# Clearing the semaphores of finished stages inside later stages, on GpSimd, in place of clearing blocks between stages

**Trace summary.** How to read it: one execution, slowest core, us unless ns; L and a number is a source line. 1 busy time by engine, 2 the same in 40 slices (tenths; PEclk the granted TensorE clock), 3 DMA queues, 4 the chain that set the end, 5 groups by cost and what they waited for, 6 DMA issues and landing times. The chain is left out here.

```text
span 3473.8 us, 51187 instructions
## 1 busy us (share of the span) xinstructions
PE 2485.0 (72%) x12468; PEld 1984.6 (57%) x12469; DVE 1594.9 (46%) x3496; ACT 1320.6 (38%) x2875; POOL 1894.3 (55%) x2005
## 2 busy tenths in 40 slices
PE   5366666666666437999608888887888878649993
PEld 4244444444444336888507676776767744437772
DVE  5366666666666750111284444444444454621115
ACT  5444444444443324444343323233233224624441
POOL 0577777777775272222117777777777710553331
PEclk9687888887888558999859999999999989769996
DMA  5455555555453352222365555555555410432227
GB/s 154 132 141 146 139 140 146 139 141 145 139 140 93 110 209 88 84 78 83 121 192 160 159 152 159 153 158 158 152 159 158 145 31 2 145 128 86 88 85 252
DMA packets 319925, 459.47 MB, mean 132 GB/s; under 512 B 56729, under 2 KB 213962, under 8 KB 319498
## 3 DMA queue, kind: packets, MB, share of 16 engines
q0 software_dynamic: 94560, 261.75, 25.4%
q1 hardware_dynamic: 212888, 180.18, 17.5%
q10 hardware_dynamic: 12276, 15.62, 1.3%
HBM read 376.96 MB, written 80.39 MB: 132 GB/s over the span
## 5 line engine op out<-in xcount | busy, mean ns | idle before, releaser
L604 POOL DMA_INDIRECT room<-h_table,src_idx x784 | 747.6, 954 | 351.5 <-issue 238.6
L2182 POOL DMA_INDIRECT em_msg<-xn_table,src_idx x784 | 748.4, 955 | 337.7 <-issue 337.7
L1109 PE MATMUL at_ps<-room,at_member 128*128 128x264 f32 x1568 | 489.7, 466 | 70.3 <-DVE room L965 65.3
L2258 PE MATMUL em_pse<-em_We,em_attr_t 128*128 128x256 f32 x1552 | 397.5, 414 | 159.5 <-DVE em_msg L2206 159.5
L2206 DVE TENSOR_TENSOR em_msg<-em_pse,em_msg 128x1024 f32<-128x1024 f32 x196 | 230.8, 1219 | 550.9 <-DMA em_msg<-xn_table,src_idx 550.9
L2311 ACT ACTIVATE em_msg<-em_msg 128x1024 f32<-128x1024 f32 x196 | 207.2, 1057 | 684.5 <-DVE em_msg L2206 677.2
L2258 PEld LDWEIGHTS em_pse<-em_We,em_attr_t 128*128 128x128 f32 x1552 | 312.6, 206 | 228.5 <-DVE em_msg L2206 170.2
L1109 PEld LDWEIGHTS at_ps<-room,at_member 128*128 128x128 f32 x1568 | 337.7, 227 | 151.0 <-DVE room L965 83.8
L2265 PE MATMUL em_psa<-em_msg,em_member 128*128 128x256 f32 x1584 | 359.7, 380 | 3.3 <-DVE acc L2216 3.3
L2265 PEld LDWEIGHTS em_psa<-em_msg,em_member 128*128 128x128 f32 x1584 | 302.1, 191 | 45.1 <-DVE acc L2216 3.7
L1814 POOL DMA_INDIRECT y_table<-room,m0e_dest x104 | 99.7, 959 | 297.3 <-DVE room L1834 290.9
(11 more groups left out here) (403 smaller groups left out, 3820.8 us busy)
## 6 DMA issues: line engine op xcount, KB each, us to landing
em_attr<-in_edge_attr_dram SPq DMA_DIRECT2D x97, 512.0 KB, 4.2
room<-x_sorted SPq DMA_DIRECT2D x105, 258.0 KB, 2.7
at_dst_row<-dst_flat SPq DMA_DIRECT2D x98, 256.0 KB, 4.0
room<-h_table,src_idx POOLq DMA_INDIRECT x784
at_resets<-reset_flat SPq DMA_DIRECT2D x784, 8.0 KB
em_msg<-xn_table,src_idx POOLq DMA_INDIRECT x784, 2.8
room<-in_x_dram SPq DMA_DIRECT2D x12, 896.0 KB, 10.1
cn_rows<-y_table SPq DMA_DIRECT2D x5, 1792.0 KB, 10.2
```

The lines of the kernel that those rows point to most:

```text
L604: pool.indirect_dma_start(msg[:, s, j, :], None, mem.h_table[:, :], bass.IndirectOffsetOnAxis(ap=mem.src_idx[:, c:c + 1].bitcast(u32), axi ...
L1109: ins = nc.tensor.matmul(sums[which], member[which][:, j, :], msg[:, s, c, :], start=(j == 0), stop=(j == CB - 1))
L2182: pool.indirect_dma_start(msg[:, s, j, :], None, mem.xn_table[:, :], bass.IndirectOffsetOnAxis(ap=mem.src_idx[:, c:c + 1].bitcast(u32), ax ...
L2258: ins = nc.tensor.matmul(ps_e[h][:, j, :], attr_t[:, s % 2, c * P:(c + 1) * P], We[:, :], start=True, stop=True)
```

**Starting point.**

| what | value |
|---|---|
| median of three timed runs | 3478.21 us (3478.12 to 3484.82) |
| time of the profiled execution | 3475.57 us |
| its span, first to last instruction | 3473.8 us |
| mean granted share of the TensorE clock | 0.864 |
| busy: PE, DVE, ACT, POOL | 72%, 46%, 38%, 55% of the span |

**Task.**

```python
edge_index = jnp.stack([src, dst])
x = x + _L0_gnn_ref(_layernorm(x), edge_index, ...)      # attention over the edges of each node
x = x + _L0_ffn_ref(_layernorm(x)[None], ...)[0]         # 2 of 8 experts, gelu, 256-512-256
x = x + _L1_gnn_ref(_layernorm(x), edge_index, edge_attr_128, ...)
x = x + _L1_ffn_ref(_layernorm(x)[None], ...)[0]         # 2 of 6 experts, relu, three layers of 256

def _L0_gnn_ref(...):
    e = leaky_relu(a_src[src] + a_dst[dst]); alpha = softmax of e over the edges of a node
    out = segment_sum(h[src] * alpha, dst) + bias; return relu(out)

def _L1_gnn_ref(...):
    msg = relu(x[src] + edge_attr @ W_edge + b_edge)
    h = (1.0 + eps) * x + segment_sum(msg, dst)
    h = relu(h @ W1 + b1) @ W2 + b2; return relu(batchnorm(h))
```

**Modification.** Semaphores are listed by the number of the stage that took them. `clear_earlier`, called by GpSimd inside a stage, clears those of all stages up to a given one that are still listed. There is no clearing block any more. Stage numbers go up by one at the head of each stage function.

```diff
 def new_semaphore(nc, mem, ctx, name):
     s = ctx.enter_context(nc.semaphore(name))
-    mem.used.append(s)
+    mem.used.setdefault(mem.stage, []).append(s)
     return s

-def clear_semaphores(nc, mem):
-
-    with nc.Block(no_gpsimd_drain=True) as block:
-        @block.gpsimd
-        def _(pool):
-            for s in mem.used:
-                pool.sem_clear(s)
-    mem.used = []
+def clear_earlier(eng, mem, last):
+
+    for name in [n for n in mem.used if n <= last]:
+        for s in mem.used.pop(name):
+            eng.sem_clear(s)
...
@@ phase_attention, end of GpSimd's program, behind the last gather
                     gather_rows(pool, mem, msg, landed, k, j)
+            clear_earlier(pool, mem, mem.stage - 1)
@@ phase_combine_norm and phase_node_hidden, which had no GpSimd program
+        @block.gpsimd
+        def _(pool):
+            clear_earlier(pool, mem, mem.stage - 1)
@@ build, at all three places
-        clear_semaphores(nc, mem)
```

More of the change, by code:

```diff
@@ L121, in phase_front @@
 def phase_front(nc, mem, a):
+    mem.stage += 1
     WN = MSG + HEADS
@@ L2493, in build @@
         mem.tick = top.enter_context(nc.semaphore("tick"))
-        mem.used, mem.top = [], top
+        mem.used, mem.stage, mem.top = {}, 0, top
         dr = lambda n, s, d=fp32: nc.dram_tensor(n, s, d, kind="Internal").ap()
```

**Outcome.** Change in run time: -0.53%.

The changed kernel took 3463.89 us in the median of six runs (3460.71 to 3468.78), the kernel before 3482.15 us in six runs beside them (3478.12 to 3490.22). The ratio is 0.9947, with a 95% interval from 0.9936 to 0.9957: faster, by more than the 0.2% that can be told. The time lies inside the range of the prediction, 1.5 us from the number. The difference does not fit as well: 18 us by these medians, 12.8 forecast, and the profiled executions differ by 11.6 us (spans 3473.8 and 3462.2). Whether all of it is, the experiments had to find.

A forecast was written before the change was run, and what follows sets the result against it. No one engine bounds the whole program; three stretches with all engines still lie on its path. Their 6.34 + 4.56 + 1.92 = 12.82 us, with clears and clock at nothing, come off 3478.21: 3465.4 us, range 3458 to 3474.

The forecast's parts named there:

- The three pauses go in full: At three joints between stages, removing the clearing blocks saves 6.34, 4.56 and 1.92 us, 12.82 us in all.
- The clears inside stages cost nothing: 215 GpSimd clears in seven lots, 14.4 us at 67 ns each, hide in idle time and are set at nothing.
- The estimate of the cover: GpSimd idle time around each lot of clears; tightest 17.8 and 14.5 us in the experts stages, at most 15% used.
- the plan load: In the first experts stage, a GpSimd load queued behind the clears with the first scatter; no time taken off for it.
- the lot in attention: 53 clears, 3.6 us, expected right behind the last gather at 1102, with 35.8 us of cover before the stage ends.
- The fetch of code behind the first pause: Rival, 7%: the first pause hides instruction fetch, costing 0.2 to 6.34 us; at the upper bound the gain is 6.5 us.
- The clock: TensorE's granted clock in both experts stages shifts against the program: 2 us of either sign, taken as nothing, 3 us spread.
- The time itself: Whole kernel: forecast median 3465.4 us, from 3478.21 less 12.82, 0.37% less.

The follow-up runs named there:

- the pauses put back: Changed kernel, its 215 clears kept, plus three blocks clearing one unused semaphore 91, 68 and 27 times: 3483.33 us, ratio 1.0003 to the kernel before.
- the third alone: Changed kernel with only the pause between node hidden and second route put back, 27 clears of an unused semaphore: 3475.55 us, ratio 0.9969 to the kernel before.
- first and second alone: Changed kernel with the first and second pauses put back and the third left out: 3479.58 us, ratio 0.9985 to the kernel before.
- clears x10: Changed kernel with each clear in the two experts stages issued ten times, 370 and 290 clears: 3479.10 us, ratio 0.9980 to the kernel before.
- empty blocks: Changed kernel with three blocks that each clear one unused semaphore once: 3467.92 us, ratio 0.9964 to the kernel before.

**Why the prediction was right, point by point.**

**The three pauses go in full.** Right. They were 12.8 us with nothing under way in them, the same 6.34, 4.56 and 1.92 us in a second profile of the kernel before, and the joints after show 0.1 us. Put back, they take the whole gain away.

**The clears inside stages cost nothing.** Right, by the steps given: the pace is the same as in the pauses, the first scatters still wait for VectorE, and with the pauses put back the 215 clears leave no trace in the time, within 5 us. The estimate of the cover holds to about 2 us, the plan load that the prediction named and did not take off: at ten times the clears the first scatters are late and 13.6 us of stage length appear. Attention needs a second look, since it took 1010.3 and 1010.5 us in the two profiles of the kernel before and 1010.1 to 1017.4 in the twelve with 53 clears in it. It goes with the granted clock of its last 40 us, in which the clears are over: 1010.1 to 1012.7 us at 0.87 to 0.91 (both profiles before, four with the clears), 1012.9 to 1014.2 at 0.83, 1016.8 and 1017.4 at 0.76. So no price of the clears is seen there, but two profiles before are few. One detail was wrong: the lot in attention was expected right behind the last gather, at 1102. It ran from 1089.1 to 1092.8, in the middle of the gathers (below).

**The fetch of code behind the first pause** (7%) was not there: the route's first load is issued at 1140.45, behind a release at 1140.4, and ScalarE, GpSimd and VectorE start by 1140.50. The Trainium skill's rule in "Runtime: NRT & Kernel Launch", section "Instruction fetch mechanics", that a branch beyond the fetched window stalls, shows at none of the three joints; whether these joints branch that far, no row shows.

**The clock was the term mis-sized.** The prediction took "nothing for it, and 3 us as spread" and looked for it in the experts stages. They did not move (397.01 and 397.57, 322.34 and 322.26 us). It is in the second route. In the four profiles with the third pause of the kernel before (1.9 us: the kernel before twice, the pauses put back, the third alone) that route took 166.33, 168.91, 168.44 and 166.24 us, mean 167.5. In the five without a third pause (the changed kernel three times, first and second alone, clears x10) it took 164.55, 165.29, 166.51, 166.53 and 164.32, mean 165.4. (The empty blocks, with 0.44 us, had 166.51.) That is 2 us more of gain than the pause's length, in means of few profiles whose ranges overlap, and it is no price of a pause: with 3.4 or 7.0 us of pause the route was as short as with none. The first route may give 0.6 us in the same way, which is not shown: 171.93 us in the mean of four profiles with the first pause in its full length (171.4 to 172.4), 171.35 in nine without one (170.9 to 171.8). The edge messages show no such difference (1002.9 and 1003.4). With both, an estimate of the gain is 12.8 + 2.0 + 0.6 = 15.4 us, a ratio of 0.9956, and that lies in all three intervals measured for the changed kernel (0.9947, 0.9961, 0.9952); 12.8 us alone, 0.9963, lies outside the first and inside the other two.

**The time itself** came out so near by luck, because two things cancelled. The median shown ahead of the prediction was of three runs, 3478.21 us, and lies low: with three more it is 3482.15 us, 3.9 us higher, and the 67 later runs of the kernel before, in the three sets, have medians of 3482.4 to 3484.8 us. The measured gain was larger by 5.4 us.

**What stays open.** The three medians of the changed kernel lie 18.3, 17.3 and 16.2 us below theirs of before, 1 to 3 us more than the 15.4 that the stages add up to; the uncertainty of the medians is as large. That the place of the route's start between the clock's changes decides was foretold for three lengths of pause and held. That place is nearly the same from one execution to the next because node hidden ends at a nearly fixed time behind a change of the clock: TensorE is busy for 99.6 of its 116.5 us in the changed kernel, the clock rises once in it, and from there to its end it took 98.4 to 99.2 us in all fourteen profiles. A pause then shifts the route's start by its length: with pauses up to 2.62 us, the pause and the wait for the first rise add up to 6.6 to 7.4 us. Why the 98.4 to 99.2 us vary, and how the place of the rise makes just these lengths of the route, stays open.

**What to carry to other kernels.**

The three stretches between two barriers in which no engine worked and no data moved were worth their length, whatever bound the stages beside them. Housekeeping like clears goes where the one engine that does it has an idle time several times as long, and ten times the work at that place shows how thick the cover is. When a pause is taken away, the stage behind starts at another place against TensorE's granted clock. The second route here, with TensorE busy for half of it in short bursts, took from 164.3 to 168.9 us through that alone. What told this from a cost of the pause itself was a longer pause: 3.38 us in place of 2.62 gave a shorter route.

**What the runs showed of the hardware that was not expected.**

GpSimd's sequencer runs ahead of its indirect transfers. In the changed kernel the 53 clears stand behind the last gather of attention in the program, but the first of them ran when twelve gathers had yet to start, the last when nine had. The timeline shows the gathers at the start and the end of the lot, and the last one:

```profile
1089.41 0.95 POOL L603 DMA_INDIRECT room<-h_table,src_idx  x1 [0.30 <-issue]
...
1093.16 0.95 POOL L603 DMA_INDIRECT room<-h_table,src_idx  x1 [0.30 <-issue]
...
1103.28 0.94 POOL L603 DMA_INDIRECT room<-h_table,src_idx  x1 [0.30 <-issue]
```

The last gather starts 14.2 us after the first clear, and the gathers' pace did not change between them (0.30 us between two). So the clears cost no time between transfers either, and here an instruction that stands behind a gather in GpSimd's program was no sign that the gather had run.
